# Marker tiles of the first and third max pass made by narrow one-input VectorE instructions

### What is the reference?

```python
def _L0_gnn_ref(x, src, dst, thetas, phis, gammas, betas):
    N = x.shape[0]
    for l in range(thetas.shape[0]):            # three rounds
        xi = x[src]
        xj = x[dst]
        e = jax.nn.relu((xj - xi) @ thetas[l].T + xi @ phis[l].T)
        agg = jax.ops.segment_max(e, src, num_segments=N)
        agg = jnp.where(agg < -1e+30, 0.0, agg)
        mu = agg.mean(axis=0)
        var = agg.var(axis=0)
        x = jax.nn.relu((agg - mu) * jax.lax.rsqrt(var + BN_EPS) * gammas[l] + betas[l])
    return x
```

### What does the change do?

In the first pass hot_b and hot_a were one comparison each for a group of eight steps: a wide tensor_tensor, whose second input is the column of node numbers broadcast over the tile. Each becomes eight tensor_scalar instructions, one for each step, with the step's column as the scalar of each partition. In the third pass marks[0] was the product of the wide tile hot_block and a broadcast column. It becomes eight tensor_scalar instructions that compare the row of indices with the step's column and multiply by the step's piece in one go, so VectorE no longer reads hot_block for it and does not wait for it; hot_block itself stays wide.

```diff
@@ CountTargets.group
-        hot_blocks(nc, env, self.hot_b[h][:], sort.col_b, g).then_inc(self.hot, 1)
-        hot_tiles(nc, env, self.hot_a[h], sort.col_a, g).then_inc(self.hot, 1)
+        for out, values, columns, width in ((self.hot_b[h], env.iota_p, sort.col_b, P), (self.hot_a[h], env.iota_a1, sort.col_a, TILES)):
+            for u in range(GROUP):
+                last = nc.vector.tensor_scalar(out=out[:, u * width:(u + 1) * width], in0=values[:],
+                                               scalar1=columns[:, g * GROUP + u:g * GROUP + u + 1], scalar2=None, op0=ALU.is_equal)
+            last.then_inc(self.hot, 1)
@@ MoveTargets.group
-        dve.wait_ge(self.block_made, g + 1)
-        nc.vector.tensor_tensor(out=bulk(self.marks[h][0][:], GROUP), in0=bulk(self.hot_block[h][:], GROUP),
-                                in1=self.pieces[0][:, g * GROUP:(g + 1) * GROUP].unsqueeze(2).broadcast_to([P, GROUP, P]),
-                                op=ALU.mult).then_inc(self.hot, 1)
+        for u in range(GROUP):
+            last = nc.vector.tensor_scalar(out=self.marks[h][0][:, u * P:(u + 1) * P], in0=env.iota_p[:],
+                                           scalar1=self.blk[:, g * GROUP + u:g * GROUP + u + 1],
+                                           scalar2=self.pieces[0][:, g * GROUP + u:g * GROUP + u + 1], op0=ALU.is_equal, op1=ALU.mult)
+        last.then_inc(self.hot, 1)
```

### Where does the old version spend its time?

One profiled execution on the slowest core, in us unless ns is written; L12 is line 12 of the kernel. 1 busy time (PEld: TensorE's weight loads), 2 busy tenths in 40 slices (PEclk: granted clock), 3 DMA queues, 4 the chain that ended last, 5 costly groups with the idle time before them and its releaser, 6 DMA issues. The chain is left out here.

```text
span 6169.6 us, 49215 instructions
## 1 busy us (share of the span) xinstructions
PE 2807.0 (45%) x13271; PEld 1640.4 (27%) x13323; DVE 3610.8 (59%) x7805; ACT 1717.2 (28%) x4386; POOL 3267.6 (53%) x3188
## 2 busy tenths in 40 slices
PE   4453000554467666798000499100130007788858
PEld 3312000322143333444000244000120004666635
DVE  8995554587757776544654442333554336777762
ACT  2271000132227663211233221233320003333422
POOL 0003777477747776001777400677647774776740
PEclk9796555755578877899555699555565558999979
DMA  0003555355635555233666533566436553999930
GB/s 9 2 1 117 198 194 199 123 204 203 204 124 189 186 184 183 99 153 131 211 210 210 196 130 143 172 210 207 165 110 218 205 205 123 344 362 344 333 89 21
DMA packets 379879, 1066.13 MB, mean 173 GB/s; under 512 B 74258, under 2 KB 162612, under 8 KB 333012
## 3 DMA queue, kind: packets, MB, share of 16 engines
q1 hardware_dynamic: 213586, 595.68, 25.4%
q0 software_dynamic: 164688, 466.32, 24.9%
q10 hardware_dynamic: 1330, 0.99, 0.1%
HBM read 541.40 MB, written 521.29 MB: 172 GB/s over the span
## 5 line engine op out<-in xcount | busy, mean ns | idle before, releaser
L777 POOL DMA_INDIRECT out_of<-table,by_source_row x936 | 981.4, 1049 | 417.5 <-issue 255.0
L777 POOL DMA_INDIRECT rows<-typed_table,by_target_row x520 | 512.0, 985 | 534.6 <-PEq L761 376.5
L777 POOL DMA_INDIRECT y<-typed_table,by_target_row x312 | 319.5, 1024 | 536.0 <-PEq L761 441.2
L804 DVE SCALAR_TENSOR_TENSOR y<-y,by_source_anew,out_of 128x256 f32<-128x256 f32 x897 | 437.3, 488 | 258.1 <-DMA out_of<-table,by_source_row 228.8
L3047 POOL DMA_INDIRECT qv<-qv_table,by_target_row x416 | 450.7, 1083 | 170.9 <-issue 124.3
L777 POOL DMA_INDIRECT rows<-table,by_target_source x416 | 414.8, 997 | 207.5 <-issue 112.4
L1435 PE MATMUL bank<-x,marks 128*128 128x416 f16 x1664 | 388.9, 405 | 186.1 <-DVE marks L1495 186.1
L1448 ACT ACTIVATE marks<-hot_block,x 128x128 f16<-128x128 f16 x1248 | 369.7, 386 | 217.9 <-DVE hot_block L1006 217.9
L777 POOL DMA_INDIRECT rows<-table,by_source_row x312 | 322.9, 1035 | 95.0 <-issue 85.6
L2101 PE MATMUL bank<-weights,turned_y 128*128 128x512 f32 x800 | 356.6, 595 | 5.5 <-ACT turned_y L2161 5.5
L1908 PE MATMUL bank<-weights,out_of 128*128 128x512 f32 x800 | 349.1, 594 | 13.3 <-DVE weights L1953 13.3
(11 more groups left out here) (582 smaller groups left out, 7221.0 us busy)
## 6 DMA issues: line engine op xcount, KB each, us to landing
states<-y SPq DMA_DIRECT2D x156, 1024.0 KB, 4.6
typed_table<-staged SPq DMA_DIRECT2D x400, 256.0 KB, 2.0
states<-state SPq DMA_DIRECT2D x78, 1024.0 KB, 4.5
states<-out_of SPq DMA_DIRECT2D x78, 1024.0 KB, 4.3
wide_states<-y SPq DMA_DIRECT2D x52, 1088.0 KB
near<-k_rows SPq DMA_DIRECT2D x416, 128.0 KB
out_of<-table,by_source_row POOLq DMA_INDIRECT x936, 3.0
table<-out_of SPq DMA_DIRECT2D x75, 128.0 KB, 1.7
```

The source lines that it names most:

```text
L777: pool.indirect_dma_start(out=rows[h][:, u * D:(u + 1) * D], out_offset=None, in_=table, in_offset=bass.IndirectOffsetOnAxis(ap=index_of[: ...
L804: nc.vector.scalar_tensor_tensor(out=state[h][:, u * D:(u + 1) * D], in0=before, scalar=marks[:, g * GROUP + u:g * GROUP + u + 1], in1=row ...
```

### How long did it take before?

| what | value |
|---|---|
| time, median of 3 (lowest to highest) | 6173.71 us (6170.95 to 6177.69) |
| span of the profiled execution, the only time it has of its own | 6169.6 us |
| VectorE busy, GpSimd busy, share of the span | 59%, 53% |
| first pass (560 to 1110 us): gathers out_of, mean | 304 of 1051 ns |
| first pass: hot_b, mean; hot_a, mean | 52 of 1216 ns; 52 of 357 ns |
| third pass (1750 to 2360 us): gathers out_of, mean | 286 of 1109 ns |
| third pass: hot_block, mean; marks, mean | 49 of 1213 ns; 48 of 1206 ns |
| third pass: folds y, mean; hot_step, mean | 268 of 487 ns; 388 of 346 ns |

### What did the forecast say?

The prediction took GpSimd's successive row gathers to bound both passes; 21 us less some 5 in the first and 41 us less perhaps a tenth in the third made about 52 us saved, so 6121 us, 8 times in 10 between 6096 and 6152.

### What happened to the run time?

The kernel now needs 0.75% less time.

The changed kernel takes 6133.7 us (median of 4 runs, 6124.31 to 6138.82) against 6175.7 us before (4 runs, 6170.95 to 6179.45): a ratio of 0.9925, 95% interval 0.991 to 0.994, 42 us faster. The span of the profiled execution fell from 6169.6 to 6122.6 us, by 47 us; the profiled execution of the changed kernel is the fastest of its four.

What follows compares the result with a forecast made beforehand.

Steps and rivals of the forecast that it cites:

- GpSimd's gathers as what bounds both passes: First and third pass: GpSimd issuing row gathers one after another sets the pace, about 10.0 us a group of eight.
- The first pass, 21 us saved by shorter gathers less 5 us for five groups made in a row at its start: First pass: about 0.4 us saved in each of 52 groups, 21 us, less some 5 us at its start.
- marks in the third pass, 41 us saved: Third pass: gathers no longer stretched to 1.73 us beside marks, saving 0.78 us a group, 41 us.
- less perhaps a tenth for gathers that drift into hot_block: Third pass: perhaps a tenth of the 41 us saving lost to gathers meeting hot_block, which stays wide.
- More VectorE work off the path: VectorE's added work stays under 10 us a group: some 8 us in the first pass, 9.5 in the third.
- One-input instructions as what lets a gather through: A gather wholly inside the third pass's run of eight one-input operations keeps its undisturbed 0.95 us.
- The way to the other side: Narrow operations also hold GpSimd up, or VectorE limits the third pass: some 0.3 us more per group, 6205 us; slower 0.06.

### Why the prediction had the direction and the main cause, and put the gain 10 us too high

The prediction put the gain at about 52 us and the kernel at 6121 us, between 6096 and 6152; measured were 42 and 6133.7. The main cause of the measured outcome: in the first and third pass the kernel goes at the pace at which GpSimd issues row gathers, and a gather that starts inside a wide VectorE instruction is held until 0.82 us after that instruction's end. The change took the wide hot_b, hot_a and marks away, and with them 21.3 us of holding in the first pass (25.2 to 3.9 us) and 38.2 in the third (38.3 to 0.1). The passes became 19.6 and 28.4 us shorter.

- GpSimd's gathers as what bounds both passes: right. Putting one wide instruction of 1.27 to 1.43 us, whose result nobody reads, into each group of the changed first pass made that pass 40.2 us longer, though VectorE idled for gathers both with and without it. In each of these passes the gathers and their gaps of 0.30 us, 520 us undisturbed, and the gathers' lost time add up to the whole.
- The first pass, 21 us saved by shorter gathers less 5 us for five groups made in a row at its start, 16 in all: measured 19.6. The saving was 21.3 us; at the start GpSimd had one gap of 2.16 us, where 5 had been allowed. That the 0.41 us of one group, taken for all 52, came so near is luck in part: before the change the gathers beside hot_b or hot_a lost from nothing to 0.93 us, 25.2 us in all, and 3.9 of that stayed.
- marks in the third pass, 41 us saved: 38.2 by the trace. With marks alone changed the kernel took 6152.03 us, 28 us less than the 6179.95 of the kernel before on the same chip, as the third pass's own 28.4 us say.
- "less perhaps a tenth for gathers that drift into hot_block", which stays wide, 4 us: this is the term that was mis-sized. The holding beside hot_block grew from 15.8 to 26.1 us, by 10.3. Before, a gather delayed by marks came out of it at a set time, which fixed where the next groups' gathers met hot_block, mostly near its end, at 0.3 us a group. Without that the gathers meet hot_block earlier as often, at 0.5 us a group; the profiles of three more kernels without the wide marks have 28 us or more beside hot_block too. That marks had set this phase is argued from the traces, not tested by itself.
- Of the 10 us, some 4 lie in the two passes: the third brought 28.4 us where 37 had been forecast, the first 19.6 where 16 had been, 48.0 us together, so two misses partly cancel. The other 6 lie outside: the second pass took 2.2 us more, the spans of the profiled executions differ by 47.0, and the medians by 42, as the profiled execution after is the fastest of four that spread over 14.5 us. The rest of the kernel varies as well: the time after the third pass was 3749 to 3766 us in the profiles of this study.
- More VectorE work off the path: right. The narrow forms took 2.8 us a group in the first pass ((80.0 + 64.8) / 52) where up to 3.7 had been allowed, and 1.86 in the third. VectorE's idle time ahead of the folds y in the third pass fell from 73.0 to 42.0 us and did not reach zero.
- One-input instructions as what lets a gather through: only partly. The prediction read it from gathers beside hot_step, the eight instructions ahead of marks in the third pass, which are both narrow and one-input. Cut into eight but with two inputs kept, the operations gave 30.2 of the 48.0 us, so most comes from the cutting; the one-input form gave the other 17.8 (pass times of 548.9 and 566.8 us against 541.8 and 556.1), in the third pass together with the wait for hot_block, which that kernel kept. A one-input instruction that is wide holds a gather that starts in it just as a two-input one does, and it holds more: in the run with the added wide instruction twelve gathers that had started 0.38 us ahead of it lost 0.83 us each, where a wide two-input instruction beginning at that point cost none of 103 gathers more than 0.01 us.
- The way to the other side, narrow instructions that hold GpSimd up as well: in this change it happened to one gather, which lost 1.27 us behind hot_block and hot_step, but it can be the rule. With hot_block cut into eight too, 24 narrow one-input instructions follow one another in the third pass, and in 44 of the 52 groups a gather was held for over 0.3 us, some across several of them: that pass took 599.7 us and the kernel 6169.25, 11 us less than the kernel before on the same chip.

The Trainium skill, "SBUF — State Buffer", section "Who interferes with whom", says that VectorE and GpSimd share a pair of memory ports, and that a VectorE instruction in a two-port mode, or one with two inputs in SBUF against a GpSimd instruction that reads SBUF, holds the pair for its whole length while the other waits. The trace agrees for the wide instructions that a gather started in: both forms held it to their end, whichever mode they ran in, which no run here shows. The same page, section "A bandwidth-pool intuition that's wrong (but worth ruling out)", gives about 115 ns from the end of a VectorE copy to the end of a blocked DMA. The trace agrees with 0.12 us where a one-input instruction began 0.34 to 0.44 us after the gather; for gathers that started inside a wide instruction it was 0.82 us, and there the measurement decides. The section first named also reports a tensor_tensor that did not stall such DMAs; here wide ones held the gathers that started inside them, and those that they met 0.38 us after their start lost nothing.

### What carries over to other kernels?

Where GpSimd issues many indirect DMAs and sets the pace, look at the duration of each issue against its undisturbed value, and at which VectorE instruction stands beside the long ones: VectorE work that is off the path by its own time can still be on it by what it holds up. Cutting a wide instruction into narrow ones can pay even where it costs VectorE more, as long as VectorE still idles for the gathers. Giving the instruction one input and leaving it wide does not help: one such instruction, added to each group of the first pass, cost 40.2 us. Cutting is no rule to apply everywhere: taking away one cause of holding moves the gathers in time against the others, and a longer run of narrow instructions can hold them as well, so each cut has to be timed.

### What did the runs show of the hardware?

The 0.82 us show in nearly every gather of the first and third passes that started inside hot_b, hot_block, marks or the added wide instruction with more than 0.13 us of it left: 431 of 434, over all profiles, ended 0.81 to 0.85 us behind it, be it a two-input comparison or product of 1.2 us or the one-input comparison of 1.27 to 1.43 us. The other three started near the end of hot_block, and the run of hot_step held them on. The same shows behind the first pass of the changed kernel, where the timeline has a one-input comparison 3200 wide and a gather from another table:

```profile
1105.62 1.86 DVE L1736 TENSOR_SCALAR hot<-end_row,own 128x3200 f32<-128x3200 bf16 x1
1106.12 2.17 POOL L1649 DMA_INDIRECT out_of<-states,by_source_last  x1 [0.30 <-issue]
```

1105.62 + 1.86 is 1107.48, and the gather ends at 1108.29, 0.81 us later.

A second kind of hold was not expected. At the start of the first pass (changed kernel) VectorE cuts the node numbers into bits with one-input instructions on 32-bit integers; three lines of the timeline there:

```profile
603.93 1.59 POOL L777 DMA_INDIRECT out_of<-table,by_source_row  x1 [0.30 <-issue]
603.95 0.39 DVE L1108 TENSOR_SCALAR tmp<-tmp 128x416 int32<-128x416 int32 x1
604.37 1.03 DVE L1109 TENSOR_SCALAR x<-tmp 128x416 bf16<-128x416 int32 x1
```

This gather began 0.44 us before the instruction of 1.03 us, and still ended 0.12 us after it (605.52 against 605.40), 0.64 us late; eleven gathers there lost 6.6 us together, before and after the change alike. The wide one-input comparison that was added to the first pass held twelve gathers in the same way, until 0.12 us behind its end, while the wide two-input instructions that began 0.38 to 0.41 us into a gather held none of 103. So a gather can be held near its end as well as near its start, and at the second place the one-input instructions held it, with bf16 and with float32 output, and the two-input ones did not. In each profile one gather that started inside this 1.03 us instruction, with over 0.5 us of it left, lost at most 0.06 us, so not every long instruction holds at the start. And narrow instructions in a row can hold a gather for over 1.6 us although each is under 0.4 us long; which moments of a gather and of the run must meet for that stays open.
